# A fused RWKV attention and mixture-of-experts layer on 8 cores: token mixes from x scaled on ScalarE and spread over the tile, one-hot tables on GpSimd, gate products at the tile's end

**Trace summary.** The page is one execution under the profiler, slowest core; times in us unless marked ns, Lnnn a source line. Parts: engine busy times, 40 slices in busy tenths (PEclk is TensorE's granted clock), DMA queues, the critical chain, the costliest instruction groups (busy, mean ns, idle before and its releaser), DMA issues.

```text
span 1233.1 us, 16859 instructions; the slowest of 8 cores (1195.3 to 1233.1 us)
## 1 busy us (share of the span) xinstructions
PE 957.6 (78%) x6009; PEld 540.8 (44%) x6009; DVE 504.1 (41%) x1191; ACT 270.2 (22%) x422; POOL 256.9 (21%) x228
## 2 busy tenths in 40 slices
PE   0589879758767865168999999996989899999300
PEld 0254345344343332035445454544657576675100
DVE  4366553894894674401123232211112122122186
ACT  0001113113212313023131221211212122121065
POOL 4111130140140030043112020210121311100383
PEclk9779968988987877568999999997989999999755
DMA  9961022202200359964919969597677776300686
GB/s 175 272 114 69 1 69 103 69 1 86 86 1 9 95 95 180 170 141 81 177 39 164 189 110 194 106 169 148 129 154 132 150 138 120 78 10 19 206 262 239
DMA packets 38258, 146.30 MB, mean 119 GB/s; under 512 B 11424, under 2 KB 15648, under 8 KB 33184
## 3 DMA queue, kind: packets, MB, share of 16 engines
q0 software_dynamic: 24064, 98.74, 43.9%
q1 hardware_dynamic: 14112, 46.49, 10.9%
HBM read 432.62 MB, written 23.07 MB: 370 GB/s over the span
## 4 chain that ended last, share of the span: by engine, by line
PE 61%; DVE 13%; issue 10%; DMA 10%; POOL 3%; ACT 2%; DVEq 1%; another core or an unknown queue 0%; ACTq 0%; SPq 0%; POOLq 0%
PE U L441 22%; PE U L456 22%; PE U L237 6%; PE U L382 5%; DMA x<-W 3%; DVE W L504 3%; DMA W<-wx,WIDX 2%; POOL W L1363 2%; DMA F<-xt 2%; PE U L253 2%; DVE W L513 2%; PE U L418 2%; PE U L275 1%; DVE W L498 1%; DVE W L522 1%
## 5 line engine op out<-in xcount | busy, mean ns | idle before, releaser
L441 PE MATMUL U<-F,W 128*128 128x128 bf16 (+2 forms) x2560 | 293.4, 277 | 10.6 <-issue 10.6
L456 PE MATMUL U<-W,F 128*128 128x512 bf16 x1280 | 287.7, 383 | 13.0 <-DMA W<-wx,WIDX 10.4
L237 PE MATMUL U<-F,W 128*128 128x512 bf16 x896 | 215.9, 403 | 60.8 <-DVE F L481 28.1
L441 PEld LDWEIGHTS U<-F,W 128*128 128x128 bf16 x2560 | 213.8, 100 | 91.0 <-issue 16.9
L456 PEld LDWEIGHTS U<-W,F 128*128 128x128 bf16 x1280 | 124.4, 99 | 160.5 <-issue 22.4
L1024 DVE TENSOR_TENSOR F<-F 128x512 bf16<-128x512 bf16 x160 | 68.2, 427 | 263.9 <-ACT F L1181 262.1
L1263 POOL DMA_INDIRECT W<-wx,WIDX x80 | 79.4, 993 | 462.6 <-PE U L456 231.3
L1181 ACT ACTIVATE F<-U 128x512 bf16<-128x512 f32 x160 | 95.5, 597 | 347.5 <-PE U L441 310.1
L237 PEld LDWEIGHTS U<-F,W 128*128 128x128 bf16 x896 | 90.5, 103 | 184.4 <-issue 96.2
L1031 DVE CAST F<-U 128x1024 bf16<-128x1024 f32 x40 | 49.0, 1224 | 244.0 <-PE U L456 223.7
L481 DVE SCALAR_TENSOR_TENSOR F<-W,CONST,F 128x512 bf16<-128x512 f32 x112 | 94.3, 850 | 31.2 <-POOL W L1232 31.2
(11 more groups left out here) (209 smaller groups left out, 572.9 us busy)
## 6 DMA issues: line engine op xcount, KB each, us to landing
W<-wx POOLq DMA_DIRECT2D x8, 2048.0 KB, 24.6
y<-F SPq DMA_DIRECT2D x40, 256.0 KB
F<-xt SPq DMA_DIRECT2D x4, 2052.0 KB, 9.3
W<-xr SPq DMA_DIRECT2D x16, 512.0 KB, 7.3
out<-W SPq DMA_DIRECT2D x16, 512.0 KB
W<-wo SPq DMA_DIRECT2D x1, 4096.0 KB, 42.9
x<-W SPq DMA_DIRECT2D x16, 256.0 KB, 2.7
F<-x POOLq DMA_DIRECT2D x1, 4096.0 KB, 18.0
```

Source lines behind the costliest of these rows:

```text
L237: ins = T_.matmul(P[bank], w[:, kc, mc * 128:(mc + 1) * 128], x[:, kc, :], start=(kc == 0), stop=(kc == KC - 1))
L441: ins = T_.matmul(P[q % 3][:, i * cols:(i + 1) * cols], w[:, k, (hb % 8) * 128:(hb % 8 + 1) * 128], XTT[g % 2][:, k, off:off + cols], star ...
L456: ins = T_.matmul(P[4 + 2 * (blk % 2) + half], HT[:, k, off:off + 128], w[:, k, :], start=(k == 0), stop=(k == HC - 1))
```

**Old kernel.**

| what | value |
|---|---|
| time, median of 3 runs (range) | 1236.53 us (1233.49 to 1246.21) |
| the profiled execution: its own time, its span | 1234.66 us, 1233.1 us |
| busy in the span: TensorE, VectorE, ScalarE, GpSimd | 957.6, 504.1, 270.2, 256.9 us |
| first 66 us: TensorE busy, granted clock, DMA | 20.94 us, 0.88, 221 GB/s |
| 240 to 330 us: TensorE, VectorE, ScalarE, GpSimd busy, clock | 67.71, 64.69, 20.62, 18.86 us, 0.85 |
| 430 to 530 us: TensorE busy, granted clock, DMA | 41.20 us, 0.67, 143 GB/s |
| 570 to 640 us: TensorE busy, granted clock, DMA | 66.90 us, 0.95, 125 GB/s |
| start of the last piece of the output projection in the chain, tiles 2, 3, 4 | 285.16, 380.52, 461.39 us |
| token indices complete; first gather of x1; first experts' matmul | 510.96, 524.89, 540.59 us |

**Computes.**

```python
xx = jnp.pad(x, ((0, 0), (1, 0), (0, 0)))[:, :-1]          # the row before
xk = x * time_mix_k + xx * (1 - time_mix_k)                # the same for xv, xr
k, v, r = proj(xk, Wk), proj(xv, Wv), proj(xr, Wr)
state = kv_t + decay * state                               # per step, kv = k * v
o = r_t * (time_first * kv_t + state)
x = layernorm(x + layernorm(out) @ Wo.T)
scores = sigmoid(x @ gate_w.T)                             # 8 experts, the best 2 of each row
# for each expert: h = square(relu((x * w_t) @ w_up.T)); out += h @ w_down.T
x = layernorm(x + moe(x))
```

**Patch.** The mix is now x(t) scaled on ScalarE (`scale_x`, four buffers: two of D and two in other free room) plus the row before times one minus the factor, on VectorE. The mixes of the next tile run from the fourth or fifth step of a tile to its end: eight beside the chain steps, sixteen between the pieces of the norms. GpSimd builds the one-hot tables, VectorE's masks are cut into pieces over four steps, the gate products of x follow the output projection, and the token tables' products lie around it. The second x tile is loaded after the second half of Wk, and of the experts' weights only two quarters are loaded ahead of the gather.

```diff
@@ -182,6 +183,7 @@
         NSUM = HOT[:, 1152:1280].bitcast(F32)
         SUMS = W8[:, 3 * SL + 12288:4 * SL].bitcast(F32)
         WNT = SLOT[3].rearrange("p (k m) -> p k m", k=KC)
+        PART6 = [W8[:, 6 * SL + 8192 + 2048 * i:6 * SL + 10240 + 2048 * i].bitcast(F32) for i in range(2)]
         MB = LASTS[:, 0:72].bitcast(BF16)[:, 0:17 * KC].rearrange("p (k n) -> p k n", k=KC)
         ZX = W8[:, 5 * SL:6 * SL].bitcast(F32).rearrange("p (j c) -> p j c", j=4)
         X1B = W8[:, 6 * SL:6 * SL + 8192].bitcast(BF16).rearrange("p (n c) -> p n c", n=4)
@@ -194,6 +196,17 @@
                        .rearrange("p (k t) -> p k t", k=KC) for b in range(2)] for i in range(3)]
         CV = F8[:, 4 * XTN + 49152:4 * XTN + 53248].bitcast(F32)
 
+
+        def parts(t):
+            return 16 if t == 0 else 24
+
+        def part(t, m):
+
+            if m % 4 < 2:
+                return D[m % 4]
+            if t < 2 or (t == 2 and m < 8):
+                return CV[:, 512 * (m % 4 - 2):512 * (m % 4 - 1)]
+            return PART6[m % 4 - 2]
 
         XG = F8[:, 0:16384].bitcast(BF16).rearrange("p (n c) -> p n c", n=RING)
...
@@ -240,17 +253,15 @@
 
             def x_gate(t):
 
-                if t == 1:
-                    eng.wait_ge(sem["d_x"], 16)
-                    eng.wait_ge(sem["d_cst"], 16)
-                else:
-                    eng.wait_ge(sem["d_x"], 16 * t)
-                    eng.wait_ge(*at("v_xg", t - 1))
+                eng.wait_ge(sem["d_x"], 16 * t)
+                bank = 1 if t == 2 else 6
                 if t == 2:
-                    eng.wait_ge(*at("v_wo", KC - 1))
+                    eng.wait_ge(*at("a_k", 1, KC - 1))
+                if t > 3:
+                    eng.wait_ge(*at("v_tok", t - 3))
                 for j in range(4):
                     for k in range(KC):
-                        ins = T_.matmul(P[6][:, j * 8:(j + 1) * 8], XT[:, k, 1 + j * 128:129 + j * 128],
+                        ins = T_.matmul(P[bank][:, j * 8:(j + 1) * 8], XT[:, k, 1 + j * 128:129 + j * 128],
                                         c("gate", k * 8, k * 8 + 8),
                                         start=(k == 0), stop=(k == KC - 1))
...
@@ -316,7 +327,7 @@
                 for mc in range(KC):
                     if mc == 0:
                         eng.wait_ge(sem["d_wka"], 16)
-                        eng.wait_ge(*at("v_mixk", t, KC - 1))
+                        eng.wait_ge(*at("v_mix", t, 7))
                     if mc == 4:
...
@@ -388,21 +404,25 @@
             x_gate(1)
             for t in range(1, NT):
                 attention(t)
-                if 1 < t < LAST:
-                    x_gate(t + 1)
+                if t == 1:
+                    fold("mean")
                 if t == 1:
                     fold("bias")
                 stats(t)
-                if t == 1:
-                    x_gate(2)
                 if t > 1:
-                    tokens(t - 1, 1, 0)
+                    eng.wait_ge(*at("v_xg", t))
+                    tokens(t - 1, 6, 128, range(4))
                 out_proj(t)
+                if t > 1:
+                    tokens(t - 1, 6, 128, range(4, 8))
+                if t < LAST:
+                    x_gate(t + 1)
             rank(LAST)
+            eng.wait_ge(*at("v_tok", LAST - 1))
             T_.matmul(P[6][:, 0:8], ONEB, CUM[:, :], start=True, stop=True
                       ).then_inc(*up("p_count", 0))
             eng.wait_ge(*at("v_z", LAST, 3))
-            tokens(LAST, 4, 0)
+            tokens(LAST, 4, 0, range(8))
             eng.wait_ge(*at("v_tab", "hot"))
             T_.matmul(P[6][:, 16:16 + NBLK], c("erow"), ONEHOT[:, :], start=True, stop=True
                       ).then_inc(*up("p_count", 1))
...
@@ -472,48 +492,38 @@
 
         @blk.vector
         def _(eng):
-            def mix(t, kc, name, dst, tm):
-
-                if kc == 0 and t >= 2:
-                    if name != "v_mixr" or t > 2:
-                        eng.wait_ge(*at({"v_mixk": "p_k", "v_mixv": "p_v", "v_mixr": "p_r"}[name], t - 2, KC - 1))
-                eng.wait_ge(*at("g_d", t, kc))
-                V.scalar_tensor_tensor(dst[t % 2][:, kc, :], D[kc % 2], c(tm, kc, kc + 1),
-                                       XT[:, kc, 0:TT], ALU.mult, ALU.add
-                                       ).then_inc(*up(name, t, kc))
-
-            def mixes(t, kc, which):
-                if "k" in which:
...
-                    mix(t, kc, "v_mixk", MK, "tmk")
-                if "v" in which:
-                    mix(t, kc, "v_mixv", MV, "tmv")
-                if "r" in which:
-                    mix(t, kc, "v_mixr", MR, "tmr")
+            def mix(t, some):
+
+                for m in some:
+                    kind, kc = divmod(m, 8)
+                    if kc == 0 and t >= (3 if kind == 2 else 2):
+                        eng.wait_ge(*at(("p_k", "p_v", "p_r")[kind], t - 2, KC - 1))
+                    eng.wait_ge(*at("a_t", t, m))
+                    V.scalar_tensor_tensor((MK, MV, MR)[kind][t % 2][:, kc, :], XT[:, kc, 0:TT],
+                                           OMT[:, m:m + 1], part(t, m), ALU.mult, ALU.add
+                                           ).then_inc(*up("v_mix", t, m))
 
             def chain(t, mc):
                 i = mc % 2
-                nxt = t + 1 < NT
+                lead = 6 if t == 0 else 4
+                ahead = range(2 * (mc - lead), 2 * (mc - lead) + 2) if mc >= lead and t + 1 < NT else []
                 eng.wait_ge(*at("p_v", t, mc))
                 eng.wait_ge(*at("a_k", t, mc))
                 V.tensor_tensor(KV[i], P[2 + i], KB[i], ALU.mult).then_inc(*up("v_kv", t, mc))
-                if nxt:
-                    mixes(t + 1, mc, "k")
+                mix(t + 1, ahead[:len(ahead) // 2])
                 eng.wait_ge(*at("v_kv", t, mc))
                 if t > 0:
                     eng.wait_ge(*at("v_state", t - 1, mc))
                 V.tensor_tensor_scan(A[i], view(DEC, mc, [0, TT]), KV[i],
                                      STATE[:, mc:mc + 1] if t > 0 else 0.0, ALU.mult, ALU.add
                                      ).then_inc(*up("v_scan", t, mc))
-                if nxt:
-                    mixes(t + 1, mc, "v")
+                mix(t + 1, ahead[len(ahead) // 2:])
                 eng.wait_ge(*at("v_scan", t, mc))
                 V.tensor_copy(STATE[:, mc:mc + 1], A[i][:, TT - 1:TT]
                               ).then_inc(*up("v_state", t, mc))
                 if t > 0:
                     V.scalar_tensor_tensor(KV[i], KV[i], c("tf", mc, mc + 1), A[i], ALU.mult, ALU.add
                                            ).then_inc(*up("v_wkv", t, mc))
-                if nxt:
-                    mixes(t + 1, mc, "r")
                 if t > 0:
                     if t > 1 and mc == 0:
...
@@ -569,7 +579,7 @@
             def x_gate(t):
 
                 eng.wait_ge(*at("p_xg", t))
-                V.tensor_copy(XE[t % 2], P[6][:, 0:32]).then_inc(*up("v_xg", t))
+                V.tensor_copy(XE[t % 2], P[1 if t == 2 else 6][:, 0:32]).then_inc(*up("v_xg", t))
 
             MEAN, MSQ, VAR, STD, RSTD0 = [SMALL[:, 4 * i:4 * i + 4] for i in range(5)]
 
...
@@ -765,57 +765,66 @@
             V.tensor_tensor(GATEL, c("gate").rearrange("p (k e) -> p k e", k=KC), GATEH, ALU.subtract
                             ).then_inc(*up("v_set", "gate"))
             V.memset(MB[:, :, 0:1], 1.0).then_inc(*up("v_set", "mb"))
-            for kc in range(KC):
-                mixes(0, kc, "k")
-                if kc > 0:
-                    mixes(0, kc - 1, "v")
-            mixes(0, KC - 1, "v")
+            V.tensor_scalar(OMT, CONST[:, CST["tmk"][0]:CST["tmk"][0] + 24], -1.0, 1.0,
+                            ALU.mult, ALU.add).then_inc(*up("v_omt"))
+            eng.wait_ge(*at("v_omt"))
+            mix(0, range(16))
             eng.wait_ge(*at("a_dec"))
             for mc in range(KC):
                 chain(0, mc)
+            mix(1, range(4, 24))
             x_gate(1)
             for t in range(1, NT):
+                more = t < LAST
+                if t > 1:
+                    part_masks = masks(t - 1)
                 for mc in range(KC):
                     chain(t, mc)
-                    if t == 1 and mc == 3:
+                    if t == 1 and mc == 4:
                         fold("sum")
                     if t == 1 and mc == 6:
                         fold("e")
+                    if t > 1 and mc < 4:
+                        next(part_masks, None)
                     if t > 1 and mc == 0:
-                        masks(t - 1)
-                    if t > 1 and mc == 3:
+                        x_gate(t)
+                    if t > 2 and mc == 0:
+                        table(t - 2, 6, 128)
+                    if t > 1 and mc == 5:
                         places(t - 1)
                         tokens(t - 1)
-                        hots(t - 1, range(4))
                 if t == 1:
```

(192 more changed lines are left out.)

19 lines of the change are left out of this document (12 added, 7 removed).

**Predicted.** In the attention stage TensorE was not taken as full: it and VectorE wait in turn for each other. Start 12, tiles 24 and hand-over 9 off, experts 9 on: 36 us off, 1200 us, range 1172 to 1230.

**Effect.** The kernel now needs 2.6% less time.

The changed kernel took 1206.04 us (median of 4 runs, 1202.13 to 1207.89) against 1236.63 us: ratio 0.9735, 95% interval 0.9685 to 0.9785. The ratio is estimated from the executions of both kernels and not from the medians, whose quotient is 0.9753. The forecast was 1200 us, 1172 to 1230. The profiled execution has a span of 1203.8 us on its slowest core. Now and then an execution runs with a lower granted clock on one half of the cores and takes longer; the ratios, and the medians of the experiments, leave such executions out.

A forecast was written before the change was run, and what follows sets the result against it.

The forecast's parts named there:

- The tiles: Attention tiles: moved mixes, masks spread over four steps and tables off VectorE take 3, 8, 8 and 5 us off, 24.
- The start: Before the tiles: first eight mixes some 13 us earlier, x no longer sharing the DMA with the weights, 12 us off.
- The hand-over: Attention to experts: only two quarters load ahead of the x1 store; with a few us given back by GpSimd's tables, 9 off.
- The experts: Experts' stage: four 2 MB quarters come later, 11 us each at 160 to 190 GB/s; part shows as waits, 9 on.
- The two last terms: Hand-over and experts' stage: 9 us off for the hand-over, 9 us on for the experts.
- The gate products behind the output projection: Attention tiles: 16 of 24 mixes per tile move behind the chain steps, beside the output projection and gate products.

**Why the total was near and three of its four terms were not.**

The changed kernel took 1206.0 us in place of 1236.6. The main cause of the gain is the place of the mixes on VectorE, the instructions that blend each row of x with the row before. In the steps of the attention stage (the eight rounds of projections and scan per tile) VectorE sets the pace, while TensorE is full in the output projection and gate products that follow. The change takes 16 of 24 mixes per tile out of the steps and puts them there. With the mixes of two tiles put back into the steps, and all else left as changed, those tiles took 100.9 and 95.6 us in place of 90.5 and 85.0, and the kernel 1220.8 us (ratio to the kernel before 0.9904, where the changed kernel has 0.9754). These 10.4 and 10.6 us are nearly the whole of what the two tiles had gained (11.6 and 11.0 us, read from a kernel with the gate products at their old place). In the steps of one such tile VectorE was busy 56.6 of 67.2 us with the mixes back and 45.4 of 56.3 us without, around 44.8 and 44.5 us of TensorE's work. That tile 1 gained its 13.3 us in the same way is inferred from it: there are no masks or tables of an earlier tile in it, but no run undid it.

Point by point:

- The tiles (forecast: 24 us off, from mixes that move, masks that are cut and tables that leave VectorE). Right in direction, under-sized: from the first gate product to the fourth output projection the mean of the cores fell from 379.8 to 341.7 us, by 38.1. The forecast took TensorE's own work as near 80 of a tile's 95 us, which leaves 15 us to gain; in tile 3 of the kernel before it was 73.0 of 95.3. It gave 3 us to the first tile, which gained 13 by like comparison, and it named three causes of which one counts. With the masks whole again the three later tiles took 4.6 us less in sum, and with the tables back on VectorE the tiles took 6.3 us more but the hand-over 6.9 us less. The forecast read TensorE's wait of 24.8 us for the masks as time to be won. Cutting them won none, probably because TensorE then waits for VectorE's other work in its place.
- The start (forecast: 12 us off, since the first mixes come 13 us earlier). This step missed: the first gate product came at 78.1 us, 1.1 us earlier. The first projection started 4.6 us sooner (22.8 for 27.4 us), not 13: the eight mixes for it were ready at 20.5 us, but on the slowest core TensorE waited until 24.8 us for the first half of Wk. Behind it the same core waited 19.7 us for the two halves of Wv. The DMA was full in the first 66 us before and after (busy share 1.03 and 1.02), and the wait for the second half of Wv, which the forecast had quoted itself, ended at 64.2 us before and at 63.8 us after in the mean of the cores. What is made ready faster ahead of such a transfer gains only what the transfer gains.
- The hand-over (forecast: 9 us off). It became 7.8 us shorter in the mean. This term came true. The store of x1 no longer holds the gather (the indexed load of its rows): the token indices now come last, and TensorE transposes the first gathered rows 4.7 us behind them in place of 16.6. GpSimd's slower tables took 6.9 us of that back, by the run that built them on VectorE again.
- The experts (forecast: 9 us on, as four quarters of the weights come late). This term was mis-sized: the stage grew by 23.9 us, from 597.2 to 621.1, and the waits of the down projections for weights grew from 9 to 11 us to 32 to 41 us. That the late loads do this is shown: with six quarters of the weights loaded ahead of the gather again in place of two, the stage took 598.8 us. The forecast took 11 us for a quarter, 44 us for four, and let all but 9 hide. In the kernel before a quarter landed every 13.2 us, and of the four about 24 us were not hidden. There was little room to hide them: in the first 100 us of the stage the DMA was busy 0.59 to 0.68 of its time before, and 0.86 to 0.92 after.
- The two last terms are one. With the loads early the store of x1 took 34.7 us to land in place of 8.1, the hand-over grew by 25.6 us and the experts' stage fell by 24.0. The order of the loads is neither a gain nor a loss here.
- What the forecast lacks is a loss in both together: hand-over and experts took 674.5 us before and 690.6 us after, and 693.7 us with the loads early. It set them at 0. The traces show what differs in either order: in GpSimd's program four one-hot tables now stand ahead of the first load of weights, and it goes out when the fourth is done. That is 0.5 us ahead of the last output projection in place of 19.6 us, and with six loads early the sixth lands 19.3 us later behind that start than before. The loss with the loads early, 19.2 us, has this size. That it is the cause is not shown, as no run had the tables on VectorE and the six loads early. In the changed kernel itself the loads are both late and in another order, and its 16.1 us are not divided.
- The gate products behind the output projection (the forecast counted them as work that hides mixes) are worth nothing by their place: with them moved back ahead of the statistics, the first expert matmul came 1.4 us later and the kernel took 1205.4 us.

So the total was near by luck, because errors met. The metric is the slowest core, so the account is that of the slower half of the cores: 1.6 (start) + 39.0 (tiles) + 9.3 (hand-over) - 20.1 (experts) - 0.3 (rest) = 29.5 us; the medians differ by 30.6. Beside the forecast of 36 us, 10 us too much at the start and 11 us too little on the experts stood against 15 us more in the tiles.

**What to carry to other kernels.**

Work on an engine that sets the pace of one phase and idles in the next is best moved by phase, not only to another engine: here the same mixes beside the projection left TensorE full, and in the steps they cost 11 us a tile. To size it, cut the stage into its phases and compare, in each, the busy time of both engines with the length. When work moves to an engine that also issues loads, look at what now stands ahead of the first load in its queue: here it was four small tables, and the loads of the next phase went out 19 us later. And count such a phase together with the hand-over into it: the order of the loads only said which of the two paid.

**What the runs showed of the hardware.**

GpSimd's additions with two inputs in SBUF (128x1024, 2.6 us) slow those of VectorE's instructions beside them that also have two inputs in SBUF. On VectorE in the changed kernel, 299 to 311 us (start us, us), with four such additions on GpSimd from 298.71 us on:

```profile
298.74 3.40 DVE L517 TENSOR_TENSOR_SCAN W<-DEC,STATE,W 128x512 f32<-128x512 f32 x1 [0.17 <-DVE W L512]
...
302.32 2.52 DVE L525 SCALAR_TENSOR_TENSOR W<-W,CONST 128x512 f32<-128x512 f32 x1
...
305.00 0.69 DVE L532 TENSOR_TENSOR W<-U,W 128x512 bf16<-128x512 f32 x1 [0.17 <-DVE W L525]
...
307.27 2.66 DVE L702 TENSOR_TENSOR PRE<-PRE,BOTH 128x8 bf16<-128x8 bf16 x3
```

With the masks whole, they ran ahead of these additions, which start at 295.38 us there (slowest core, 280 to 312 us):

```profile
285.84 0.69 DVE L532 TENSOR_TENSOR W<-U,W 128x512 bf16<-128x512 f32 x1 [0.17 <-DVE W L525]
...
290.40 0.69 DVE L702 TENSOR_TENSOR PRE<-PRE,BOTH 128x8 bf16<-128x8 bf16 x3
...
293.68 1.28 DVE L517 TENSOR_TENSOR_SCAN W<-DEC,STATE,W 128x512 f32<-128x512 f32 x1 [0.17 <-DVE W L512]
...
295.14 0.74 DVE L525 SCALAR_TENSOR_TENSOR W<-W,CONST 128x512 f32<-128x512 f32 x1
```

The three tiny additions of the masks take 0.69 us alone and 2.66 us beside GpSimd, the multiply-add (L525) 0.74 and 2.52 us, the scan 1.28 and 3.40 us (two other scans beside such additions took 1.67 us). The product L532, which has one of its inputs in PSUM, takes 0.69 us in both places. That pieces of the cut masks fell under them may be why whole masks were not slower; this was not isolated. The Trainium skill, "GPSIMD Engine Reference", section 8 (Key points), says that GpSimd shares its SBUF interfaces with VectorE and contends with instructions that have two SBUF inputs; the trace agrees. The same page, section 4.1, puts GpSimd at about half of VectorE's speed for elementwise work with two inputs and near line rate with one; here, with one tensor input of 128x128, it was 3.1 times slower (947 and 306 ns), and the measurement decides.

A small store suffers from loads of another queue: four stores of 256 KB landed 8.1 us after issue (median) with two quarters of weights loaded ahead of the gather and 34.7 us with six. The Trainium skill, "DMA: Bandwidth & Descriptors", section "Queues, rings and completion order", says that each DMA engine takes turns, packet by packet, between the queues that have work. By that rule alone a small store would not wait for most of the loads; the measured 34.7 us, in which two to three quarters land at 13.2 us each, speak against it, and what in the path holds the store stays open.

In each profiled execution the experts' stage was 14 to 25 us longer on one half of the cores (608.6 against 585.7 us before, 628.7 against 613.5 us after), with the same program and weights. Which half it is changed between executions. No run here tells why.
